# First experts: the weighting of eight expert outputs is divided among VectorE, ScalarE and GpSimd, and the statistics are taken in the same loop

### What does this kernel compute?

```python
def _L1_ffn_ref(x, Wr, We):            # x: (B, T, 128), We: (8, 128, 128), two experts a token
    logits = jnp.einsum('btd,ed->bte', x, Wr)
    top_vals, top_idx = jax.lax.top_k(logits, 2)
    w = jax.nn.softmax(top_vals, axis=-1)
...
    expert_out = jnp.einsum('becd,edf->becf', expert_in, We)
...
    return jnp.einsum('btk,btkd->btd', w, gathered)

x = x + _L1_ffn_ref(_layernorm(x, axis=-1), L1_ffn_Wr, L1_ffn_We)
x = x + _L2_xattn_ref(_layernorm(x, axis=-1), ...)   # the next layer norm takes mean and variance of x
```

### What does the change do?

VectorE weighs and adds only the experts 0 to 3 onto X (8 instructions a unit). ScalarE weighs the experts 4 to 7 out of PSUM into a new tile `share`, 8 activations a unit, with two slots. GpSimd sums the four parts of both tiles in three additions of 128x256, each waiting for the one before, and adds the sum onto X with a fourth. TensorE now waits for both VectorE and ScalarE before it reuses the slot. VectorE takes the `bn_stats` of a unit two units later in the same loop, once GpSimd has added, and `stats4` is called with `collected=True`, so that its loop of 64 `bn_stats` falls away.

```diff
--- before.py
+++ after.py
@@ -1439,13 +1439,16 @@
 def stage_experts1(nc, R, A):
 
     USED = 32
+    EV, EA = 4, 4
+    PER = 2 * EV
     with Stage(nc, "experts1") as st:
         we = st.sb("we", [P, E1 * D])
         xs = st.sb("xs", [P, 2, 2 * P])
+        share = st.sb("share", [P, 2, EA, 2, D])
 
         ps = [[[st.ps(f"ps{s}_{k}_{h}", [P, 512]) for h in range(2)] for k in range(2)] for s in range(2)]
         wload, xload = st.sem("wload"), [st.sem("xload0"), st.sem("xload1")]
-        prod, used = st.sem("prod"), st.sem("used")
+        prod, used, scaled, paired, summed = (st.sem(n) for n in ("prod", "used", "scaled", "paired", "summed"))
         with nc.Block() as block:
             @block.sync
             def _(sp):
@@ -1464,7 +1467,8 @@
 
                 def body(u, s, j):
                     pe.wait_ge(xload[s], j * 16 + 16)
-                    pe.wait_ge(used, (u - 1) * 2 * E1 + USED)
+                    pe.wait_ge(used, (u - 1) * PER + USED)
+                    pe.wait_ge(scaled, free_at(u))
                     for k in range(2):
                         for h in range(2):
                             m = pe.matmul(ps[s][k][h][:], xs[:, s, k * P:k * P + P], we[:, h * 512:h * 512 + 512],
@@ -1472,21 +1476,59 @@
                     m.then_inc(prod, 1)
                 two_slots(pe, NT // 2, body)
 
+            @block.scalar
+            def _(act):
+                act.sem_inc(scaled, 2)
+
+                def body(u, s, j):
+                    act.wait_ge(prod, done_at(u))
+                    act.wait_ge(summed, free_at(u))
+                    for k in range(2):
+                        for n in range(EA):
+                            e = EV + n
+                            m = act.activation(share[:, s, n, k, :], ps[s][k][e // 4][:, (e % 4) * D:(e % 4) * D + D],
+                                               ACT.Copy, scale=R.wt[:, ds((u * 2 + k) * E1 + e, 1)])
+                    m.then_inc(scaled, 1)
+                two_slots(act, NT // 2, body)
+
+            @block.gpsimd
+            def _(gp):
+                gp.sem_inc(summed, 2)
+
+                def body(u, s, j):
+                    gp.wait_ge(scaled, done_at(u))
+                    total = share[:, s, 0, :, :]
+                    gp.tensor_tensor(total, total, share[:, s, 1, :, :], ALU.add).then_inc(paired, 1)
+                    gp.wait_ge(paired, u * 3 + 1)
+                    gp.tensor_tensor(total, total, share[:, s, 2, :, :], ALU.add).then_inc(paired, 1)
+                    gp.wait_ge(paired, u * 3 + 2)
+                    gp.tensor_tensor(total, total, share[:, s, 3, :, :], ALU.add).then_inc(paired, 1)
+                    gp.wait_ge(paired, u * 3 + 3)
+                    gp.wait_ge(used, u * PER + PER + USED)
+                    x = tiles_of(R.X, u * 2, 2)
+                    gp.tensor_tensor(x, x, total, ALU.add).then_inc(summed, 1)
+                two_slots(gp, NT // 2, body)
+
             @block.vector
             def _(dve):
                 dve.sem_inc(used, USED)
 
                 def body(u, s, j):
                     dve.wait_ge(prod, done_at(u))
-                    for e in range(E1):
+                    for e in range(EV):
                         for k in range(2):
                             i = u * 2 + k
                             x = tile_of(R.X, i)
-                            dve.wait_ge(used, u * 2 * E1 + 2 * e + k - 1 + USED)
+                            dve.wait_ge(used, u * PER + 2 * e + k - 1 + USED)
                             dve.scalar_tensor_tensor(out=x, in0=ps[s][k][e // 4][:, (e % 4) * D:(e % 4) * D + D],
                                                      scalar=R.wt[:, ds(i * E1 + e, 1)], in1=x, op0=ALU.mult,
                                                      op1=ALU.add).then_inc(used, 1)
-                two_slots(dve, NT // 2, body)
+
+                def measure(u, s, j):
+                    dve.wait_ge(summed, done_at(u))
+                    for k in range(2):
+                        dve.bn_stats(tile_of(R.stats, u * 2 + k), tile_of(R.X, u * 2 + k))
+                pipelined(dve, NT // 2, ((0, body), (2, measure)))
 
 
 def stage_project2(nc, R, A, qkv, mean, rstd, nbias):
@@ -2529,7 +2571,7 @@
             stage_norm_T(nc, R, "norm3", A["f1_wrT"], E1, R.lg)
             stage_route(nc, R, "route3", E1, True, CAP)
             stage_experts1(nc, R, A)
-        stage_stats(nc, R, "stats4")
+        stage_stats(nc, R, "stats4", collected=True)
         with (nc.sbuf_tensor("qkv", [P, NT, 3 * D], F32) as qkv, nc.sbuf_tensor("mean3", [P, 3 * NT], F32) as mean3,
               nc.sbuf_tensor("rstd3", [P, 3 * NT], F32) as rstd3, nc.sbuf_tensor("nbias3", [P, 3 * NT], F32) as nbias3):
             stage_project2(nc, R, A, qkv, mean3, rstd3, nbias3)
```

### What did one profiled run look like?

How to read it: one execution, slowest core, us unless ns; L and a number is a source line. 1 busy time by engine, 2 the same in 40 slices (tenths; PEclk the granted TensorE clock), 3 DMA queues, 4 the chain that set the end, 5 groups by cost and what they waited for, 6 DMA issues and landing times. The chain is left out here.

```text
span 3170.6 us, 67610 instructions
## 1 busy us (share of the span) xinstructions
PE 2397.7 (76%) x17530; PEld 1840.4 (58%) x17561; DVE 2162.6 (68%) x5707; ACT 1438.8 (45%) x3361; POOL 915.6 (29%) x1039
## 2 busy tenths in 40 slices
PE   4777770599869999999996876698359907299993
PEld 2223330488638888888884325587149804189993
DVE  4569999544355666766666898899855576655574
ACT  2433331377628888888884004354313332134441
POOL 4046664000059200000000000464064410277436
PEclk9889995699979999999998998799679957699997
DMA  4343340011127444444441001000022204133323
GB/s 132 147 140 116 115 117 5 21 51 50 49 78 217 126 99 97 96 96 96 99 97 27 30 23 56 10 0 2 17 68 83 72 12 121 52 109 113 96 83 110
DMA packets 239760, 247.88 MB, mean 78 GB/s; under 512 B 37141, under 2 KB 174888, under 8 KB 237640
## 3 DMA queue, kind: packets, MB, share of 16 engines
q1 hardware_dynamic: 216570, 196.03, 22.3%
q0 software_dynamic: 23120, 51.05, 5.2%
HBM read 98.95 MB, written 72.48 MB: 54 GB/s over the span
## 5 line engine op out<-in xcount | busy, mean ns | idle before, releaser
L406 PE MATMUL norm_ps<-ident,norm_xh 128*128 128x128 f32 x256 | 55.2, 360 | 227.4 <-DVE norm_xh L375 220.7
L1388 POOL IOTA route_rev<- 128x8 int32 x1 | 0.1, 145 | 674.6 <-SPq L1385 674.6
L622 POOL TENSOR_TENSOR mlstm_kbd<-mlstm_kT,bd16q 128x512 f32<-128x512 f32 x128 | 132.1, 1053 | 211.6 <-DMA mlstm_kT<-in_ctxT 197.3
L406 PEld LDWEIGHTS norm_ps<-ident,norm_xh 128*128 128x128 f32 x256 | 39.9, 184 | 253.8 <-issue 233.2
L2152 PE MATMUL experts_psY<-proj,experts_hT 128*128 x1248 | 165.8, 276 | 0.0
L2218 DVE COPY experts_hT<-experts_psT 128x512 f32<-128x512 f32 x156 | 107.9, 691 | 84.5 <-PE experts_psT L2144 84.5
L1657 POOL TENSOR_TENSOR linear_n<-linear_n,linear_gm 128x384 f32<-128x384 f32 x64 | 64.0, 1000 | 337.1 <-DMA linear_em<-in_l_mask 275.0
L2152 PEld LDWEIGHTS experts_psY<-proj,experts_hT 128*128 128x128 f32 x1248 | 152.5, 193 | 0.2 <-issue 0.2
L1486 DVE SCALAR_TENSOR_TENSOR X<-experts_ps,wt,X 128x128 f32 x512 | 138.8, 344 | 17.7 <-PE experts_ps L1470 11.4
L1470 PE MATMUL experts_ps<-experts_we,experts_xs 128*128 128x512 f32 x256 | 119.8, 612 | 32.9 <-DVE X L1486 25.6
L2072 POOL DMA_INDIRECT slots<-XH,pos x128 | 123.2, 963 | 73.3 <-issue 38.7
(11 more groups left out here) (414 smaller groups left out, 7674.0 us busy)
## 6 DMA issues: line engine op xcount, KB each, us to landing
attend_vv<-attend_vraw SPq DMA_DIRECT2D x512, 128.0 KB
khop<-hop_kh SPq DMA_DIRECT2D x16, 1024.0 KB
mlstm_kh<-khop SPq DMA_DIRECT2D x64, 256.0 KB
slots<-attend_nil POOLq DMA_DIRECT2D x232, 64.0 KB, 2.3
experts_xt<-slots SPq DMA_DIRECT2D x232, 64.0 KB
outs<-experts_y SPq DMA_DIRECT2D x232, 64.0 KB
mlstm_vv<-in_ctx SPq DMA_DIRECT2D x128, 64.0 KB
G<-scan_gb POOLq DMA_DIRECT2D x16, 512.0 KB
```

The source lines that it names most:

```text
L622: m = gp.tensor_tensor(kbd[:, s, b, :, :], bcast_mid(kT[:, s, b * S:b * S + S], H0), bcast_in(R.bd16q[:], S), ALU.mult)
```

### How fast was the old version?

| | |
|---|---|
| Median time | 3168.69 us |
| The profiled execution: its own time, its span | 3172.19 us, 3170.6 us |
| Mean granted clock of TensorE | 0.894 of full speed |
| PE busy over the span | 2397.7 us (76%) |
| DVE (VectorE) busy over the span | 2162.6 us (68%) |
| ACT (ScalarE) busy over the span | 1438.8 us (45%) |
| POOL (GpSimd) busy over the span | 915.6 us (29%) |
| 1745 to 1896 us, the experts' stage: PE, DVE, ACT, POOL busy | 119.80, 138.67, 0.00, 0.00 us |
| the same stretch: granted clock | 0.99 |
| 1896 to 1930 us, statistics and the start of the next stage: PE, DVE, ACT busy | 7.73, 23.51, 5.81 us |

### What was predicted before the run?

The prediction took VectorE to bound the experts' stage before and TensorE after: 3168.7 - 30 (loop) - 19 (statistics stage) + 3 (last unit) = 3123 us, range 3110 to 3142, with 0.95 for faster.

### What happened to the run time?

Run time went down by 1.6%.

| | before | after |
|---|---|---|
| Median time | 3167.19 us (4 runs, 3165.03 to 3170.46) | 3116.57 us (4 runs, 3110.70 to 3118.74) |
| Ratio after to before | | 0.9836, 95% interval 0.9819 to 0.9854 |
| Span of the profiled execution | 3170.6 us | 3116.6 us |
| Experts' stage and statistics, from the first expert matmul to the first instruction on the collected statistics | 1745.4 to 1916.33: 170.9 us | 1746.1 to 1864.97: 118.9 us |

A forecast was written before the change was run, and what follows sets the result against it.

The forecast's parts named there:

- VectorE bounds the stage, TensorE will bound it after: Experts' stage: VectorE bounds at 4.53 us a unit before; TensorE, needing 3.4 us fed without a gap, bounds afterwards.
- A unit takes about 3.6 us: Experts' loop after the change: one of 32 units takes about 3.6 us, from the slot's return in two periods.
- the round trip of a slot: Experts' loop: TensorE's 3.7 us, ScalarE's 3.1 us and some 0.3 us of handoffs fit in two periods.
- ScalarE's share: Experts' loop: eight activations a unit at 0.39 us each, 3.1 us as an upper estimate.
- The saving of 30 us in the loop: Experts' loop: 32 units, each 0.93 us shorter, save 30 us.
- The statistics stage loses about 19 us: Statistics stage: its bn_stats loop, 15.8 us and 4.4 us idle, leaves entirely; about 19 us lie on the path.
- VectorE was put at 2.9 us a unit: Experts' loop afterwards: VectorE's 8 weighings (2.2 us) and two bn_stats (0.5 us) take about 2.9 us with waits.
- About 3 us more at the end: Last unit: ending through ScalarE, GpSimd and the last bn_stats instead of 16 weighings costs about 3 us more.
- GpSimd's additions stretch while VectorE reads the same memory: Experts' stage, strongest way to slower: all additions at 1.25 us give about 3178 us, half 3142 us; slower has 0.02.
- GpSimd's four additions: Experts' loop: four 128x256 additions a unit, with a handoff each, take 3.2 us, below TensorE.

### Why was the prediction right, and which term of it was mis-sized?

The forecast was 3123 us in a range of 3110 to 3142, a saving of 46 us; measured were 3116.6 us, a saving of 50.6 us, and 52.0 us in the stretch from the first expert matmul to the averaging of the statistics. Main cause of the result: taking half of the weighing off VectorE let TensorE run without a gap, 3.43 instead of 4.53 us a unit, and gave VectorE the idle time in which the statistics cost nothing. With the division alone the kernel took 3135.1 us, and with the statistics moved alone 3164.4 us, against 3167.3 before. So the division is worth 32 us, the move by itself 3 us (its interval just reaches no change), and both together 51 us: some 15.6 us of the gain exist only in the combination, close to the busy time of the 64 bn_stats (15.8 us).

- "VectorE bounds the stage, TensorE will bound it after": right. TensorE's waits for VectorE, 25.6 us, are gone, and its only idle time is the first load. With ScalarE and GpSimd left idle and four experts not weighed, TensorE filled the same stretch just as fully, and the time was 3115.8 us.
- "A unit takes about 3.6 us": this is the mis-sized term. It took 3.43 us, and 0.17 us on 32 units are 5.4 of the 6.0 us by which the stretch lost more than forecast. The forecast took the unit's time from the round trip of a slot: TensorE's and ScalarE's work on one unit and the handoffs have to fit into two periods. It put ScalarE's share at 8 x 0.39 = 3.1 us, after the activations of a norm stage that have both scale and bias from memory; the sum is 3.55 us a period, and rounding it up to 3.6 was 1.6 of the 5.4 us. The weighing has only its scale in memory, and stands 0.27 us apart: 2.2 us. TensorE's 3.7, ScalarE's 2.2 and 0.3 us of handoffs make 6.2 us in two periods, under 2 x 3.43, so the round trip does not bind at all, and TensorE's own 3.43 us do. The Trainium skill, "ScalarE: Activation LUTs", section "What ACT_TABLE_LOAD costs", states 186 ns + 0.833 ns a column for immediate scale and bias and about 93 ns for each operand given by pointer; for 128 columns that is an estimate of 386 ns with one and 479 ns with two. The traces agree: 383 ns here, 481 ns in the group with both. Activations of the same shape from PSUM that have neither take 278 ns.
- "The saving of 30 us in the loop": 32 x 1.10 = 35 us, for the reason above.
- "The statistics stage loses about 19 us": right; the 20.2 us from VectorE's last instruction in the experts' stage to the first averaging became 0.85 us, and putting the loop back cost 18.5 us of time (19.0 in the stretch). That it is free in the experts' loop was priced rightly: VectorE was put at 2.9 us a unit and has 2.75.
- "About 3 us more at the end": from VectorE's first weighing to its last instruction it was 145.0 us before (1751.1 to 1896.1) and 112.7 us after (1751.4 to 1864.1). That is 32.3 us less, where 32 units at 1.10 us less, counted as the forecast counts them, would give 35.2; so the tail costs 2.9 us.
- "GpSimd's additions stretch while VectorE reads the same memory", the way to slower: it did not happen. All 128 additions took 0.721 to 0.730 us beside VectorE's weighings, which read one operand from PSUM and one from SBUF, and beside bn_stats. The Trainium skill, "GPSIMD Engine Reference", section "Specifications", names contention with VectorE instructions that have two SBUF inputs or use a 2-port mode; the weighings have one SBUF tensor, and the trace agrees. What a weighing with two SBUF tensors would do in this stage, no run here shows. The 1.25 us on which this way to slower rested was measured in the mLSTM stage of the kernel before. There VectorE instructions with both operands in SBUF ran beside GpSimd's, and the two stretched each other, to 1.17 us instead of 0.73 (GpSimd) and 1.21 instead of 0.68 (VectorE). A VectorE instruction of that stage with one operand in PSUM took 0.67 to 0.68 us all 64 times. The weighings are of this second kind.
- GpSimd's four additions were put at 3.2 us a unit, below TensorE; they need 3.31. With half of TensorE's columns left out, the unit fell only from 3.43 to 3.31 us, with GpSimd setting the pace, and the time (3118.8 us) not at all. So the order of the engines was right, but the distance between the first and the second bound is 0.12 us a unit. TensorE as the bound hid it.

### What carries over to other kernels?

When work moves off the engine that bounds a loop, price the loop by the next engine and look for the one after that: here TensorE bounds at 3.43 us and GpSimd at 3.31, so halving TensorE's columns shortened the stretch of 119 us by only 4 us. Work of another stage can be hidden in an engine's idle time only once that engine is no longer the bound: moving the same bn_stats saved 3 us without the division and 18.5 us with it. Price an instruction by a row of the same operands, not only of the same shape: activations of 128x128 with two operands from memory stood 0.39 us apart, and those with one 0.27.

### What did the runs show of the hardware?

- Three chained additions on GpSimd, each waiting for the one before, start 0.81 us apart at a duration of 0.73 us. Before the fourth, which has a wait for a second semaphore and an address from the loop counter, the gap was 0.29 us instead of 0.08, though what it waits for from VectorE had ended 2.5 us before it started. Which of the two costs the 0.2 us was not tried.
- An activation that reads PSUM and takes its scale from memory stood 0.27 us apart from the next at 128 columns, and one from SBUF with scale and bias from memory 0.39 us. One such activation takes 383 and 481 ns, and one from PSUM with no operand from memory 278 ns. What of the difference between 383 and 481 ns comes from the source and what from the second operand, no run here separates.
- A GpSimd instruction with its operands in SBUF and a VectorE instruction with both operands in SBUF stretch each other. In these lines from the mLSTM stage of the kernel before (start us, duration us, instruction), each instruction that starts while one of the other kind runs takes longer than it does alone, 0.73 us for GpSimd's L629 and 0.68 us for VectorE's L680 and L703:

```profile
280.67 0.73 POOL L629 TENSOR_TENSOR mlstm_vbd<-mlstm_vv,vmask 128x256 f32<-128x256 f32 x1
281.06 0.88 DVE L680 TENSOR_TENSOR mlstm_dg<-g,delta 128x512 f32<-128x512 f32 x1 [0.26 <-PE mlstm_psA L643]
...
284.26 0.67 DVE L696 TENSOR_TENSOR mlstm_kh<-mlstm_psQ,mlstm_kh 128x512 f32<-128x512 f32 x1
...
285.20 1.03 DVE L680 TENSOR_TENSOR mlstm_dg<-g,delta 128x512 f32<-128x512 f32 x1 [0.27 <-remote]
285.64 1.17 POOL L629 TENSOR_TENSOR mlstm_vbd<-mlstm_vv,vmask 128x256 f32<-128x256 f32 x1
286.16 1.21 DVE L703 TENSOR_TENSOR mlstm_cc<-mlstm_kh,mlstm_dec 128x512 f32<-128x512 f32 x1
```

  Two GpSimd instructions, one after the other, filled 283.64 to 285.69. Beside them L680 took 1.03 us, while L696, which reads one operand from PSUM, kept its 0.67 us.
